# Group 0's operand stack picked by TensorE, and the second q made inside group 0

## What was changed

Group 0's stack is no longer loaded from DRAM: TensorE multiplies the parts by 0/1 matrices, which GpSimd writes, and VectorE and ScalarE copy the sums out of PSUM. The parts of all groups are stored to DRAM already repeated in stack order, so a stack is four loads instead of twelve. The second batch's q is made, rotated, split and stored within group 0's second pass. Group 0's scores use six banks, the last group's second pass four. The steps of gate, v, routing and shares stand between group 0's score units. ScalarE normalises the second batch. GpSimd scatters six row blocks before group 0's second pass and 26 during it. The first expert visit moves from group 0 to group 1, and group 6 has two more. `bo` joins `b3` in the bias matmul.

```diff
-VISIT_AT = {0: (15, 17), 1: (2, 4, 7, 9, 11, 15)}
-for _n in range(2, 6):
+VISIT_AT = {1: (4, 7, 9, 11, 15, 17)}
+for _n in range(2, 7):
     VISIT_AT[_n] = (2, 4, 7, 9, 11, 15, 17)
-VISIT_AT[6] = (2, 4, 7, 9, 11)
+FIRST_ROWS_AT = PAIRS + 2
...
-ROUTE_PE_AT = 7
-ROUTE_AT = 15
+FIRST_RING, USUAL_RING, LAST_RING = (2, 3, 0, 1, 4, 5), (2, 3, 4), (2, 3)
+LAST_P_BANKS = (0, 1, 4, 6)
...
+GATE_STEPS, ROUTE_STEPS, SHARE_STEPS = 9, 9, 5
+TAKE_V_AT, ROUTE_PE_AT, ROUTE_AT, SHARES_AT = 9, 7, 17, 27
+Q1_MAKE_AT, Q1_ROPE_AT, Q1_PART_AT = {2: 0, 7: 1}, {4: 0, 9: 1}, {10: 0, 12: 1, 14: 2}
...
-SCATTER_AT = {0: 2, 2: 2, 4: 3, 6: 3, 8: 3, 10: 3}
-SUM_AT = {LAST_AT - PAIRS + 3 + _i: _i for _i in range(8)}
+SCATTERS_FIRST = 6
+SCATTER_AT = {0: 1, 1: 1, 2: 1, 3: 1, 4: 1, 5: 3, 6: 3, 7: 3, 8: 3, 9: 3, 10: 3, 11: 3}
+SUM_AT = {LAST_AT - PAIRS + 8 + _i: _i for _i in range(8)}
...
-    q_dram = nc.dram_tensor("q_parts", (NG, PARTS, DH, HPG * T), BF16).ap()
-    k_dram = nc.dram_tensor("k_parts", (NG, PARTS, DH, T), BF16).ap()
+    q_dram = nc.dram_tensor("q_rows", (B, GROUPS, 2, HPG // 2, len(PRODUCTS), DH, T), BF16).ap()
+    k_dram = nc.dram_tensor("k_rows", (len(PRODUCTS), GROUPS, DH, B, 2, T // 2), BF16).ap()
...
# sync queue
+            def store_q(b, c):
+
+                for i, (a, other) in enumerate(PRODUCTS):
+                    if a == c:
+                        sp.dma_start(q_dram[b, :, :, :, i].rearrange("g z h d t -> (g z h) d t"), q_part[:, a, :])\
+                            .then_inc(q_stored[b], 16)
...
+            for c in range(PARTS):
+                sp.wait_ge(part_done, Q0_DONE[c])
+                store_q(0, c)
+                sp.wait_ge(part_done, K_DONE[c])
+                store_k(c)
...
+            sp.wait_ge(q_stored[0], 16 * len(PRODUCTS))
+            sp.wait_ge(k_stored, 16 * len(PRODUCTS))
+            for m in (1, 2):
+                load_stack(m)
             sp.wait_ge(blanked, 2)
...
# ScalarE
+                if b:
+                    act.wait_ge(less_done, 1)
+                    for i in range(TB):
+                        ins = nc.scalar.activation(xn[:, TB + i, 0:D], xs[:, TB + i, :], ACT.Identity,
+                                                   bias=less[:, i:i + 1], scale=rstd[:, TB + i:TB + i + 1])
...
# VectorE
+                if q in Q1_ROPE_AT:
+                    rope_q(1, Q1_ROPE_AT[q], bank[6], bank[7])
+                if q in Q1_PART_AT:
+                    part_q(1, Q1_PART_AT[q])
...
# TensorE
+            for a in range(PARTS):
+                pe.wait_ge(part_done, Q0_DONE[a])
+                for h in range(HPG // 2):
+                    for c in range(2):
+                        mm = pe.matmul(bank[2 + 2 * h + c][0:rows, :], pick_q[:, h, a, :], q_part[0:32, a, 512 * c:512 * (c + 1)],
+                                       start=(a == 0), stop=(a == PARTS - 1), skip_group_check=True)
+                    if a == PARTS - 1:
+                        mm.then_inc(picked_made, 1)
+                pe.wait_ge(part_done, K_DONE[a])
+                for c in range(2):
+                    mm = pe.matmul(bank[c][0:rows, :], pick_k[32 * c:32 * (c + 1), a, :], k_part[32 * c:32 * (c + 1), a, :],
+                                   start=(a == 0), stop=(a == PARTS - 1), skip_group_check=True)
+            mm.then_inc(picked_made, 1)
```

More of the change, by code:

```diff
@@ L201 @@
 assert len(RING_AT) == len(RING)
-ROUTE_PE_AT = 7
-ROUTE_AT = 15
-Q1_ROUND_AT = (0, 1, 4)
-Q1_LAST_AT = 2
+FIRST_RING, USUAL_RING, LAST_RING = (2, 3, 0, 1, 4, 5), (2, 3, 4), (2, 3)
+LAST_P_BANKS = (0, 1, 4, 6)
+RING_BANK, RING_BEFORE, RING_LAST = [], [], {}
+for _r in range(len(RING)):
+    _banks = FIRST_RING if _r < UNITS else LAST_RING if _r >= RING_AT["out", NG - 2, 1] else USUAL_RING
+    RING_BANK.append(_banks[_r % len(_banks)])
+    RING_BEFORE.append(RING_LAST.get(RING_BANK[_r]))
+    RING_LAST[RING_BANK[_r]] = _r
+GATE_STEPS, ROUTE_STEPS, SHARE_STEPS = 9, 9, 5
+TAKE_V_AT, ROUTE_PE_AT, ROUTE_AT, SHARES_AT = 9, 7, 17, 27
+Q1_MAKE_AT, Q1_ROPE_AT, Q1_PART_AT = {2: 0, 7: 1}, {4: 0, 9: 1}, {10: 0, 12: 1, 14: 2}
+PICKS = 2 * len(PRODUCTS) * (HPG // 2 + 1)
 SCATTERS = NTB
-SCATTER_AT = {0: 2, 2: 2, 4: 3, 6: 3, 8: 3, 10: 3}
-SUM_AT = {LAST_AT - PAIRS + 3 + _i: _i for _i in range(8)}
+SCATTERS_FIRST = 6
+SCATTER_AT = {0: 1, 1: 1, 2: 1, 3: 1, 4: 1, 5: 3, 6: 3, 7: 3, 8: 3, 9: 3, 10: 3, 11: 3}
+SUM_AT = {LAST_AT - PAIRS + 8 + _i: _i for _i in range(8)}
 def blocks_of(part):
@@ L304, in attention_and_experts @@
         y = sb("y", [P, Y_RING, D])
-        y_all = [xs, sb("y_second", [P, NTB, D])]
+        y_all = [xn[:, :, :].rearrange("p i c -> p (i c)")[:, 0:NTB * D].rearrange("p (i c) -> p i c", c=D),
+                 sb("y_second", [P, NTB, D])]
+        rope_a, rope_b = [y_all[1][:, TB * i:TB * (i + 1), :].rearrange("p i c -> p (i c)") for i in range(2)]
+        less = sb("less", [P, TB])
+        eights = sb("eights", [HALF, DH])
+        pick_q = sb("pick_q", [32, HPG // 2, PARTS, HALF + M_ROW], BF16)
+        pick_k = sb("pick_k", [HALF, PARTS, HALF + M_ROW], BF16)
         bank = [ctx.enter_context(nc.psum_tensor(f"bank{i}", [P, 512], F32)) for i in range(8)]
-        p_bank = bank[0:2]
-        r_bank = bank[2:5]
         o_bank = bank[5]
@@ L329, in attention_and_experts @@
         xn_done = sem("xn_done")
+        xn_on_act = sem("xn_on_act")
+        less_done = sem("less_done")
+        picks_made = sem("picks_made")
+        picked_made = sem("picked_made")
+        built_by_dve = sem("built_by_dve")
+        built_by_act = sem("built_by_act")
         xT_made = sem("xT_made")
@@ L339, in attention_and_experts @@
         q_stored = [sem(f"q_stored{b}") for b in range(B)]
-        q_first = sem("q_first")
-        k_stored = [sem(f"k_stored{b}") for b in range(B)]
+        k_stored = sem("k_stored")
         gate_due = sem("gate_due")
@@ L386, in attention_and_experts, with p_bank @@
         waited = sem("waited")
-        STACK_DMAS = 2 * 2 * PARTS
-        PART_BASE = {"q0": 0, "k": 2 * PARTS, "q1": 3 * PARTS}
+        STACK_DMAS = 4
+        Q0_DONE, K_DONE, Q1_DONE = [2, 5, 8], [3, 6, 9], [11, 13, 15]
         block = ctx.enter_context(nc.Block())
+        def p_bank(n, u):
+            return bank[LAST_P_BANKS[u % 4]] if n == NG - 1 else bank[u % 2]
         def wait_apart(eng, semaphore, value):
@@ L401, in _, with load_stack @@
         def _(sp):
-            def load_stack_q(m):
+            def load_stack(m):
                 slot, _ = slot_turn(m)
+                b, g = divmod(m, GROUPS)
                 for z in range(2):
                     r = HALF * z
[L407 to L422, removed]
+                    sp.dma_start(qs[r:r + M_ROW, slot, :], q_dram[b, g, z].rearrange("h k d t -> (k d) h t"))\
+                        .then_inc(stack_loaded[slot], 16)
+                    sp.dma_start(ks[r:r + M_ROW, slot, :], k_dram[:, g, :, b].rearrange("k d c t -> k d (c t)"))\
+                        .then_inc(stack_loaded[slot], 16)
             def load_expert(j):
@@ L471, in store_k @@
[L471 to L490, removed]
+            def load_minus(z, slots, loaded):
+                r = HALF * z + M_ROW
+                n = slots[1] - slots[0]
+                sp.dma_start(ks[r:r + PARTS, slots[0]:slots[1], :],
+                             zrow[PARTS:2 * PARTS, 0:T].unsqueeze(1).to_broadcast([PARTS, n, T])).then_inc(loaded, 16)
@@ new lines, in _, with store_k @@
+            load_minus(0, (1, SLOTS), minus_loaded)
+            load_minus(1, (0, SLOTS), minus_loaded)
+            def store_q(b, c):
[3 more added lines that the diff above has]
+                            .then_inc(q_stored[b], 16)
+            def store_k(c):
+                for i, (a, other) in enumerate(PRODUCTS):
+                    if other == c:
+                        sp.dma_start(k_dram[i].rearrange("g d b c t -> (b c) (g d) t"), k_part[:, other, :])\
+                            .then_inc(k_stored, 16)
@@ L610, in _, with place_picks @@
                                pattern=[[1, E], [-1, E]], channel_multiplier=0).then_inc(tables_made, 1)
-            for b in range(B):
-                pool.wait_ge(x_loaded[b], 16)
+            pool.memset(pick_q[:, :, :, :], 0.0)
+            pool.memset(pick_k[:, :, :], 0.0)
+            pool.wait_ge(ident_loaded, 16)
+            link(pool.tensor_tensor(eights[:, :], ident[0:HALF, 0:DH], ident[0:HALF, 32:32 + DH], ALU.add))
+            def place_picks(tile, column, blocks):
+                for i in blocks:
+                    pool.tensor_copy(tile[:, DH * i:DH * (i + 1)], column[0]).then_inc(picks_made, 1)
+                    pool.tensor_copy(tile[:, HALF + DH * i:HALF + DH * (i + 1)], column[1]).then_inc(picks_made, 1)
+            for a in range(PARTS):
+                for h in range(HPG // 2):
+                    place_picks(pick_q[:, h, a, :], [ident[0:32, DH * (2 * z + h):DH * (2 * z + h + 1)] for z in range(2)],
```

(193 more changed lines are left out.)

113 lines of the change are left out of this document (50 added, 63 removed).

## The program it belongs to

```python
xn = layernorm(x)                                   # (2, 1024, 128)
q, k, v = heads(xn@Wq+bq), heads(xn@Wk+bk), heads(xn@Wv+bv)   # 16 heads of 8; k, v have 4 groups
q, k = rope(q), rope(k)
scores = where(causal, q @ k.T / sqrt(8), -inf)
attn = softmax(scores) @ v
a = attn @ Wo + bo
top 2 of 8 experts by xn @ Wg.T, w = softmax(top values)
m = sum_e comb[t, e] * ((silu(xn@W1[e].T+b1[e]) * (xn@W2[e].T+b2[e])) @ W3[e].T + b3[e])
out = x + a + m
```

## The kernel as it stood

| what | value |
|---|---|
| median of 3 runs | 394.41 us (393.36 to 395.66) |
| profiled execution, its span | 391.29 us, 389.5 us |
| busy: PE, DVE, ACT, POOL | 75%, 77%, 56%, 46% of the span |
| experts' up matmuls (L1191), 39 visits | 46.1 us busy |
| experts' down matmuls (L1209), 39 visits | 24.0 us busy |
| exponentials (L669), 288 | 156.4 us busy, 595 ns each |

### Its profile

How to read it: one execution, slowest core, us unless ns; L and a number is a source line. 1 busy time by engine, 2 the same in 40 slices (tenths; PEclk the granted TensorE clock), 3 DMA queues, 4 the chain that set the end, 5 groups by cost and what they waited for, 6 DMA issues and landing times.

```text
span 389.5 us, 7824 instructions
## 1 busy us (share of the span) xinstructions
PE 291.5 (75%) x2297; PEld 141.4 (36%) x2297; DVE 299.6 (77%) x980; ACT 218.7 (56%) x484; POOL 179.7 (46%) x241
## 2 busy tenths in 40 slices
PE   0494143230686799979989998999999899998994
PEld 0251020000112345535535553554455355362342
DVE  3999589770558498988898888889888988863932
ACT  1144300000455388767877885877788678746861
POOL 5301300374565056645556853866475558421111
PEclk9998555555569699999999998999999899997999
DMA  8201399646011154424343442554254330026021
GB/s 265 83 3 56 101 127 141 139 136 184 27 36 48 43 135 128 149 58 132 104 114 110 141 134 60 149 156 129 68 155 132 113 90 15 23 69 158 0 62 48
DMA packets 37789, 39.16 MB, mean 101 GB/s; under 512 B 5362, under 2 KB 29042, under 8 KB 37620
## 3 DMA queue, kind: packets, MB, share of 16 engines
q1 hardware_dynamic: 35332, 33.93, 34.0%
q0 software_dynamic: 2272, 4.67, 3.6%
q10 hardware_dynamic: 144, 0.07, 0.2%
HBM read 28.20 MB, written 10.26 MB: 99 GB/s over the span
## 4 chain that ended last, share of the span: by engine, by line
PE 49%; DVE 14%; SPq 12%; ACT 10%; issue 5%; DMA 5%; POOL 4%; DVEq 0%; ACTq 0%; POOLq 0%
PE bank L1168 13%; PE bank L1191 10%; PE bank L1135 9%; ACT pt L669 8%; PE bank L1110 5%; DVE xs L773 4%; PE bank L1209 4%; SPq L409 3%; POOL rows_by_expert L580 3%; SPq L469 3%; SPq L494 2%; DVE mx_a L776 2%; DVE xn L886 2%; PE bank L1178 2%; PE bank L1150 2%
## 5 line engine op out<-in xcount | busy, mean ns | idle before, releaser
L669 ACT ACTIVATE pt<-bank 128x512 f32<-128x512 f32 x288 | 156.4, 595 | 118.9 <-PE bank L1135 107.5
L773 DVE CUSTOM_DVE_ANT_0 xs<-bank,cn 128x512 f32<-128x512 f32 (+3 forms) x256 | 111.7, 486 | 23.5 <-PE bank L1110 21.8
L776 DVE TENSOR_REDUCE mx_a<-bank 128x1 f32<-128x512 f32 x128 | 82.5, 681 | 14.8 <-PE bank L1110 13.9
L1110 PE MATMUL bank<-ks,qs 48*128 48x512 bf16 (+3 forms) x384 | 63.4, 366 | 38.9 <-DVE mx_a L776 17.8
L1168 PE MATMUL bank<-pt,vt 128*32 128x512 f32 (+3 forms) x768 | 84.2, 528 | 1.2 <-POOL pt L563 1.0
L563 POOL TENSOR_SCALAR_AFFINE_SELECT pt<-pt 128x512 f32<-128x512 f32 x64 | 40.2, 640 | 87.2 <-ACT pt L669 86.5
L1135 PE MATMUL bank<-qs,ks 51*128 51x512 bf16 (+3 forms) x336 | 52.0, 349 | 24.8 <-DMA qs<-mrow 13.3
L580 POOL DMA_INDIRECT rows_by_expert<-xn,row_i x32 | 30.9, 965 | 40.3 <-DMA rows_by_expert<-blank 31.2
L1191 PE MATMUL bank<-xg_t,w_up 128*128 128x128 f32 x312 | 46.1, 292 | 0.0
L1135 PEld LDWEIGHTS bank<-qs,ks 51*128 51x128 bf16 x336 | 13.1, 94 | 84.8 <-ACT pt L669 56.3
L587 POOL DMA_INDIRECT outputs_by_token<-y,xg x39 | 39.2, 1005 | 8.9 <-issue 4.9
(11 more groups left out here) (126 smaller groups left out, 262.4 us busy)
## 6 DMA issues: line engine op xcount, KB each, us to landing
w_up<-in_wa SPq DMA_DIRECT2D x39, 258.0 KB, 2.7
w_down<-in_wd SPq DMA_DIRECT2D x39, 128.0 KB, 2.8
xg<-rows_by_expert SPq DMA_DIRECT2D x13, 193.5 KB, 3.3
rows_by_expert<-blank SPq DMA_DIRECT2D x3, 645.0 KB, 12.9
cn<-in_const SPq DMA_DIRECT2D x1, 1796.0 KB, 11.1
qs<-q_parts SPq DMA_DIRECT2D x16, 96.0 KB
xs<-in_x SPq DMA_DIRECT2D x2, 512.0 KB, 5.8
qs<-q_parts SPq DMA_DIRECT2D x16, 64.0 KB
```

What stands on the lines that cost most here:

```text
L669: nc.scalar.activation(pt[:, g % 4, at:at + 512], p_bank[u % 2][:, :], ACT.Exp).then_inc(exp_done, 1)
L773: ins = dve.tensor_tensor_reduce(junk[:, r % len(r_bank), c:c + w], src, cnc("mask")[:, 512 - w:512], 1.0, MASKED, ALU.add, ALU.max, dst)
L776: ins = dve.tensor_reduce(dst, src, AX_X, ALU.max)
L1110: mm = pe.matmul(d[:, c:c + w], qs[rows, slot, q0:q0 + P], ks[rows, slot, s0:s0 + w], start=True, stop=True)
```

## Expected

The prediction took the beginning as the bound: 99.5 us before group 0's first exponential. Its sum was 394.4 - 15 (group 1 earlier) + 3.6 (visits) - 2 (banks), about 381 us, range 372 to 389.

## Timing with the edit

The kernel now needs 4.4% less time.

The kernel after takes 375.56 us (median of 4 runs, 373.64 to 376.68), against 393.88 us before (389.92 to 395.66): a ratio of 0.9555, 95% interval 0.950 to 0.961, or about 17.5 us. The two profiled executions are 14.6 us apart (376.68 against 391.29 us): that of after is the slowest of its four, and that of before a quick one. So the trace shows 14.6 us of it.

What follows compares the result with a forecast made beforehand.

Steps and rivals of the forecast that it cites:

- The parts 2 us sooner: Before group 0's first scores: ScalarE takes half of the normalising, so q's and k's parts are ready some 2 us sooner.
- TensorE's picking of the stack and the copies out of PSUM: Between group 0's parts and first scores: picks and three rounds of copies cost about 2 us; first scores at 34 us.
- From first scores to maxima 34.6 us: In group 0, from first scores to the maxima's last cast: unchanged at 34.6 us, so maxima are done near 68 us.
- The wait in the sync queue gone: Group 0's maxima no longer lie 12 us behind the second q's stores and weights; first exponential near 78 us.
- The sum, 21 us sooner: At group 0's first exponential: it starts near 78 us instead of 99.5, a gain of about 21 us.
- About 6 us given back because masks wait behind scatters: In group 0, 26 scatters (33 us) run ahead of a mask; group 1 starts about 15 us earlier instead of 21.
- Two more visits in group 6: Two expert visits move from group 0 to group 6, at 1.8 us of TensorE each, adding 3.6 us.
- Four banks in the last group return 2 us: In the last group: its four banks return perhaps 2 us.
- Transfers as the way to slower: Sixfold stores add about 1.1 MB; blanking and scatters end as late as before, giving 397 us; chance of slower 0.04.

## Looking back

### Why the prediction was right in direction and range, and where it missed

The time was forecast at 381 us, range 372 to 389, faster. It is 375.56 us.

**Main cause.** Group 0's second pass starts 26.4 us sooner, at 73.1 instead of 99.5 us, and 14.6 us of that reach the end in the traced pair. Of the 26.4 us, 13.1 are earlier first scores (31.0 instead of 44.13 us), 1.6 a shorter way from there to the maxima, and 11.7 a shorter way from the cast maxima to the first exponential. What starts it sooner is that group 0's operand stack no longer goes through DRAM (with group 0's stack loaded from DRAM again the kernel took 386.5 us, 10.6 us more by the ratios), that the second q's stores no longer stand ahead of the maxima in the sync queue (with six such stores put back there it took 382.6 us, 7.0 us more), and that GpSimd's addition beside the normalising is gone (with it put back 383.14 us, 8.5 us more). The three prices were each taken from the full kernel and need not add up to 17.5 us. Their size is less sure than their sign: in most of these executions the mean granted clock (the share of TensorE's full 2.4 GHz) was lower (0.850 to 0.866) than in those of the kernel after (0.875 to 0.881). The few at 0.875 or more took 384.6, 378.4 and 379.7 us in that order, which is some 9, 3 and 4 us more; whether the lower clock belongs to the edits or to chance is open. The 24 stack loads that left the maxima's way in the queue were not tested.

**The parts 2 us sooner, because ScalarE takes half of the normalising: a larger term left out.** They came 6.3 us sooner (27.29 against 33.56 us). Most of that has another cause, which the change's description holds and the prediction overlooked: the bias moved into the bias matmul, so GpSimd's 4.49 us addition went away. Beside it VectorE's first eight normalising instructions took 6.2 us, without it 2.3; with it alone put back 6.5 us, and the parts came 4.4 us later. That leaves 1.9 us, about the 2 us forecast, for ScalarE's half and for transposing after four tiles instead of eight; no run took these two apart.

**TensorE's picking of the stack and the copies out of PSUM, about 2 us: low.** From the last rounding to the first scores took 3.7 us, at a granted clock of 0.50 (1.2 GHz). With GpSimd's addition put back it took 2.4 us, also at 0.50; but in the 3.7 us ahead of it the clock was 0.97 there, against 0.72 in the 3.3 us ahead of it in the kernel after, so the picks were less far behind the roundings. Even so the first scores came at 31.0 us, not 34.

**From first scores to maxima 34.6 us, as before: near.** It took 33.0 us.

**The wait in the sync queue gone: right.** From the cast of the maxima to the first exponential took 9.1 us (20.8 before); 10 were forecast. The sum, 21 us sooner, was thus 5.4 us short of 26.4. That this is also the distance from 381 to 375.56 us is chance. In the traced pair the end came 14.6 us sooner, only 1.2 more than the 13.4 that the forecast's terms add up to, because misses cancelled: 4.6 us more at the start of group 1 (19.6 instead of 15), against 1.3 lost from there to group 6, 0.3 more for the visits, and 1.8 of the last group's banks that did not come. The other 4 us lie between these two executions and the medians.

**About 6 us given back because masks wait behind scatters: size right, cause half right.** It was forecast that 26 scatters ahead of a mask would take the lead at group 1 from 21 to 15 us. The lead over the kernel before fell by 6.8 us from group 0's first exponential to group 1's, and on the path of the trace stood scatter, mask, product. But with half of the scatters left out group 1 started at 117.9 us instead of 119.8, and the median was 374.06 us (368.14 to 375.03); with the second q left out instead, at 118.0 us and 375.89 us. With both left out it started at 106.5 us and the kernel took 365.03 us. So two things hold group 1 back until almost the same moment: the mask behind the scatters, and group 1's maxima, which the second q delays. It delays them twice: with half of the scatters left out, leaving out the second q as well brought their cast 7.9 us forward, and took away the 4.1 us that they stood in the sync queue behind its last store. The prediction took the second q off the way to group 0's maxima and did not ask what it would delay in group 0, where it went.

**Two more visits in group 6, 3.6 us: near.** From group 6's first exponential to group 7's took 39.5 instead of 35.6 us, 3.9 more. TensorE was busy 4.8 us longer in this stretch (37.63 against 32.79 us), at a mean granted clock of 0.92 against 0.95. No run put the visits back.

**Four banks in the last group return 2 us: did not come.** From group 7's first exponential to the end took 36.1 us, 36.3 before. On the chain of the kernel after stands what the later visits bring there: the expert outputs' store and load, and the sums that wait for them. No run tested this.

```profile
343.12 2.25 DMA outputs_by_token<-y,xg
...
345.94 5.51 DMA y_second<-outputs_by_token
...
351.55 0.62 DVE xs L900 x2
```

**Transfers as the way to slower: not met.** The way to a slower kernel was that more stores might keep the blank rows and the scatters as late as before, for 397 us (394.4 + 3.6 is 398). The bytes written grew by 1.97 MB, from 10.26 to 12.23, rather than the 1.1 forecast, and all transfers from 39.16 to 40.54 MB, but the blank rows were issued earlier, from 42.10 instead of 50.31 us: the first scatter, which waits for them, ran at 69.34 us, against 73.76 before.

### What to carry to other kernels

When work moves off the start into a later stage, look at what it will stand ahead of in each in-order queue there: here a store moved away from one group's maxima came to hold the next group's for 4.1 us, and the work that makes what it stores held them up for 7.9 us more. When taking one of two suspects away changes nothing, take both away before acquitting either; here the next group started 1.8 and 1.9 us sooner without the one or the other, and 13.3 us sooner without both. And list the small instructions that a change drops, with what runs beside them: a 4.5 us addition on an idle engine cost the busy one 4 us.

### What the runs showed of the hardware

GpSimd's 128x2048 addition, reading SBUF for 4.49 us, did not slow VectorE's 128x128 tensor_scalar by a share: one instruction was stopped for the whole of it (4.43 us before, 4.44 with the addition put back, and at most 0.49 without it). The Trainium skill, "SBUF — State Buffer", section "Who interferes with whom", says that VectorE in the modes that use both ports and GpSimd hold the shared ports exclusively, so that the later one blocks fully. This case's trace agrees that the block is whole, with 4.44 us beside 4.49; that the instruction ran in such a mode, no run here shows.

Left open are the size of that addition's price in the time, 3.0 us in the traces and 7.6 in the medians, and, with six more stores put ahead of the maxima in the sync queue, the part of their price that appears only after the first exponential.
